# Sparse graph attention layer: stores on GpSimd's queue, four projections beside the first sort, adjacency work over 14 steps

**Trace summary.** How to read it: one execution, slowest core, us unless ns; L and a number is a source line. 1 busy time by engine, 2 the same in 40 slices (tenths; PEclk the granted TensorE clock), 3 DMA queues, 4 the chain that set the end, 5 groups by cost and what they waited for, 6 DMA issues and landing times.

```text
span 681.0 us, 8271 instructions
## 1 busy us (share of the span) xinstructions
PE 514.9 (76%) x2353; PEld 392.7 (58%) x2353; DVE 480.3 (71%) x1149; ACT 319.8 (47%) x673; POOL 333.0 (49%) x342
## 2 busy tenths in 40 slices
PE   2899999353455467878598797998999577999990
PEld 1565565242333355657486576776877455777880
DVE  7454666745878898898977999799855799960121
ACT  1534244236364254656474343564554534555641
POOL 6100000047650446885377087888888888621113
PEclk9899999787777687878798798998999788999995
DMA  8999999999999566778375034546553344300001
GB/s 232 355 406 404 372 404 401 371 318 418 409 418 378 226 224 266 265 235 288 143 270 163 9 117 115 155 128 180 153 166 97 108 144 125 94 23 16 17 16 48
DMA packets 55968, 147.76 MB, mean 217 GB/s; under 512 B 14781, under 2 KB 29885, under 8 KB 47729
## 3 DMA queue, kind: packets, MB, share of 16 engines
q1 hardware_dynamic: 36016, 92.05, 36.1%
q0 software_dynamic: 19904, 55.16, 25.3%
HBM read 141.32 MB, written 20.97 MB: 238 GB/s over the span
## 4 chain that ended last, share of the span: by engine, by line
DVE 44%; PE 38%; issue 7%; POOL 4%; DMA 2%; ACT 2%; POOLq 1%; DVEq 0%; ACTq 0%
PE bank L1231 9%; PE bank L1134 7%; PE bank L1218 6%; PE bank L1116 6%; DVE ring L958 6%; DVE score L939 5%; DVE ring L938 5%; DVE ring L962 4%; POOL ring L535 3%; PE bank L1118 3%; DMA ring<-rec_scratch,rec 2%; DVE words_left L788 2%; DVE ring L763 2%; PE bank L1198 2%; DVE words L792 2%
## 5 line engine op out<-in xcount | busy, mean ns | idle before, releaser
L535 POOL DMA_INDIRECT ring<-rec_scratch,rec x172 | 221.3, 1287 | 52.4 <-issue 52.4
L590 ACT ACTIVATE adj_b_sb<-adj_i_sb 128x2048 bf16<-128x2048 int32 x64 | 121.8, 1905 | 112.6 <-DMA adj_i_sb<-in_adj 98.3
L1218 PE MATMUL bank<-h1T,w_sb 128*128 128x256 f32 x512 | 123.8, 394 | 9.6 <-ACT uT L664 9.6
L1231 PE MATMUL bank<-w_sb,uT 128*128 128x256 f32 x512 | 126.0, 402 | 3.2 <-ACT uT L664 3.1
L531 POOL DMA_INDIRECT ring<-rec_scratch,rec x32 | 42.2, 1320 | 156.8 <-issue 145.2
L1218 PEld LDWEIGHTS bank<-h1T,w_sb 128*128 128x128 f32 x512 | 99.4, 199 | 27.3 <-issue 13.8
L1231 PEld LDWEIGHTS bank<-w_sb,uT 128*128 128x128 f32 x512 | 101.4, 203 | 20.1 <-ACT uT L664 5.5
L1134 PE MATMUL bank<-adj_b_sb,bit_diag 128*128 128x256 bf16 x512 | 80.3, 322 | 14.1 <-DVE adj_b_sb L779 14.1
L664 ACT ACTIVATE uT<-bank,b_sb 128x256 f32<-128x256 f32 x128 | 58.0, 474 | 69.1 <-PE bank L1218 69.1
L1134 PEld LDWEIGHTS bank<-adj_b_sb,bit_diag 128*128 128x128 bf16 x512 | 59.1, 116 | 31.5 <-issue 13.4
L1116 PE MATMUL bank<-early,ring 128*128 128x512 f32 x128 | 63.0, 616 | 18.0 <-DMA early<-in_bv 12.4
(11 more groups left out here) (135 smaller groups left out, 703.5 us busy)
## 6 DMA issues: line engine op xcount, KB each, us to landing
adj_i_sb<-in_adj SPq DMA_DIRECT2D x64, 1024.0 KB, 8.6
rec_scratch<-y_sb SPq DMA_DIRECT2D x12, 384.0 KB, 9.2
ring<-in_xT SPq DMA_DIRECT2D x32, 128.0 KB, 7.8
rec_scratch<-uT SPq DMA_DIRECT2D x10, 384.0 KB, 9.7
rec_scratch<-ring SPq DMA_DIRECT2D x10, 384.0 KB, 9.7
ring<-rec_scratch,rec POOLq DMA_INDIRECT x204, 4.7
rec_scratch<-in_x SPq DMA_DIRECT2D x8, 384.0 KB, 9.0
rec_scratch<-in_x SPq DMA_DIRECT2D x2, 512.0 KB, 10.9
```

Source lines behind the costliest of these rows:

```text
L535: pool.indirect_dma_start(ring[:, u + 2 + i, :], None, kv_rows, bass.IndirectOffsetOnAxis(rec[:, s, i:i + 1], 0), bounds_check=2 * N - 1, ...
L590: nc.scalar.activation(adj_b_sb[:, i % BB, :], adj_i_sb[:, i % AB, :], ACT.Square, accum_out=row_sum[:, t, half:half + 1]).then_inc(adj_ca ...
L1218: ins = nc.tensor.matmul(ff1_ps_at(u, f), w1_sb[:, k, f * P:(f + 1) * P], h1T[:, k, :], start=k == 0, stop=k == KD - 1)
L1231: nc.tensor.matmul(ff2_bank(u, i)[:, 0:D], uT[:, f, i * P:(i + 1) * P], w2_sb[:, f, :], start=f == 0, stop=False)
```

**Starting point.**

| | before |
|---|---|
| device time, median of 3 runs (lowest to highest) | 680.5 us (680.41 to 680.86) |
| the profiled execution's own time / its span | 682.82 us / 681.0 us |
| PE busy | 514.9 us (76%) |
| DVE busy | 480.3 us (71%) |
| ACT busy | 319.8 us (47%) |
| POOL busy | 333.0 us (49%) |
| DMA, moved in all and mean | 147.76 MB, 217 GB/s |
| chain that ended last, by engine | DVE 44%, PE 38%, issue 7%, POOL 4%, DMA 2% |

**Reference program.**

```python
mask = adj.astype(jnp.float32) + jnp.eye(n, dtype=jnp.float32)
q = (h @ Wq.T + bq).reshape(n, N_HEADS, D_K)      # k and v alike
scores = jnp.einsum('nhd,mhd->hnm', q, k) / jnp.sqrt(jnp.float32(D_K))
scores = jnp.where(mask[None, :, :] == 0, jnp.float32(-1000000000.0), scores)
attn = jax.nn.softmax(scores, axis=-1)
ctx = jnp.einsum('hnm,mhd->nhd', attn, v).reshape(n, D_MODEL)
h1 = _layer_norm(h + ctx @ Wo.T + bo, ln1_g, ln1_b)
ff = jax.nn.relu(h1 @ W1.T + b1) @ W2.T + b2
h2 = _layer_norm(h1 + ff, ln2_g, ln2_b)
```

**Patch.** Six things change together.

- The copies of x and the stores of q, k and v are issued by GpSimd on its own queue instead of by SyncE, whose queue keeps the loads.
- Of the 32 projections, 28 are spread over the ten steps of the prologue; the last four run beside the first sort, two ahead of count_classes and two behind place_rows.
- The 40 adjacency halves left after the prologue are spread over 14 steps in place of 13: (3, 3, 4, 3, 3, 3, 2, ...) in place of (4, 4, 4, 4, 3, 2, ...). The second sort's class_rows moves from step 4 to step 5, the third's from 13 to 14; gathers of the second group start at step 7 at the earliest in place of 6.
- The second group's sort, still in one step, has its banks changed from 3 and 1 to bank 4, the first group's from 3 and 1 to 6 and 7.
- Weights of the feed-forward part are loaded later, between adjacency halves, and waited for at ff1 under a semaphore of their own.
- The four small column vectors come in as 14 rows by GpSimd and are turned by one transpose on TensorE, instead of word by word.

```diff
-    LISTED = (0, 6, 17)
+    LISTED = (0, 7, 17)
...
-    JSTEP = [range(T * a // TG, T * (a + 1) // TG) for a in range(TG)]
+    LEFT = 4
+    JSTEP = [range((T - LEFT) * a // TG, (T - LEFT) * (a + 1) // TG) for a in range(TG)] + [range(T - LEFT, T)]
...
-    CASTS = (4,) * 4 + (3, 2, 3, 3, 2, 3, 2, 3, 3)
+    QUICK = 8
+
+    CASTS = (3, 3, 4, 3, 3, 3, 2, 3, 3, 2, 3, 3, 3, 2)
...
-            at, to = ((3, 1), (3, 1), (5, 5))[g]
+            at, to = ((6, 7), (4, 4), (5, 5))[g]
...
             for a in range(TG):
                 half_in(2 * a + 3)
-                x_copy(JSTEP[a])
-                if a >= 1:
-                    for j in JSTEP[a - 1]:
-                        rec_store(j)
                 half_in(2 * a + 4)
                 for j in JSTEP[a]:
                     xT_load(j + XB)
             half_in(2 * TG + 3)
-            for j in JSTEP[TG - 1]:
-                rec_store(j)
-            weights_in(consts_in, (wo_sb[:, :, :], woT), (w1_sb[:, :, :], w1T), (w2_sb[:, :, :], w2T))
-
-            for i in range(2 * TG + 4, 2 * (TG + AHEAD)):
+            weights_in(consts_in, (wo_sb[:, :, :], woT))
+            for i in range(2 * TG + 4, 2 * (TG + AHEAD) + AB):
                 half_in(i)
-            vectors_in(consts_in, (g2_sb[:, :], ln2_g), (be2_sb[:, :], ln2_b))
-            columns_in(consts_in, (b1_sb[:, :], b1), (g1_sb[:, :], ln1_g), (be1_sb[:, :], ln1_b), (b2_col[:, :], b2))
-            for i in range(2 * (TG + AHEAD), 2 * (TG + AHEAD) + AB):
+            weights_in(layers_in, (w1_sb[:, :, :], w1T))
+            half_in(2 * (TG + AHEAD) + AB)
+            weights_in(layers_in, (w2_sb[:, :, :], w2T))
+            vectors_in(layers_in, (g2_sb[:, :], ln2_g), (be2_sb[:, :], ln2_b))
+            for i in range(2 * (TG + AHEAD) + AB + 1, 2 * T):
                 half_in(i)
...
+            def x_copy(rows):
+
+                at = slice(rows[0] * P, (rows[-1] + 1) * P)
+                pool.dma_start(rec_dram[at, 0:D], x[at, :]).then_inc(x_out, 16)
+
+            def rec_store(j):
+                pool.wait_ge(kv_taken, j + 1)
+                pool.wait_ge(q_taken, j + 1)
+                pool.dma_start(rec_dram[j * P:(j + 1) * P, D:4 * D], rec_out_sb[j % JB]).then_inc(rec_out[j % JB], 16)
...
+            for dst, v in ((0, b1), (KF, ln1_g), (KF + KD, ln1_b), (KF + 2 * KD, b2)):
+                pool.dma_start(h1T[dst:dst + v.shape[0] // P, 0, 0:P], v.rearrange("(k p) -> k p", p=P)).then_inc(col_rows_in, 16)
+            for rows in JSTEP:
+                x_copy(rows)
+                for j in rows:
+                    rec_store(j)
...
             class_rows(0)
             spread_totals(0)
+            for j in JSTEP[TG][0:2]:
+                take_projection(j)
             rank_rows(0)
             turns(0)
+            for j in JSTEP[TG][2:]:
+                take_projection(j)
             take_lists(0)
...
             pe.wait_ge(consts_made, 2)
+            for j in JSTEP[TG][0:2]:
+                project(j)
             count_classes(0)
             place_rows(0)
+            for j in JSTEP[TG][2:]:
+                project(j)
             turn_lists(0)
+            pe.wait_ge(col_rows_in, 4 * 16)
+            pe.wait_ge(q_taken, T)
+            nc.tensor.transpose(bank[2][:, 0:KF + 3 * KD], col_rows, ident[0:KF + 3 * KD, 0:KF + 3 * KD]).then_inc(cols_ps, 1)
             for i in range(2 * TG, 2 * (TG + AHEAD)):
                 pack(i)
-            pe.wait_ge(consts_in, CONSTS_IN)
...
             def ff1(u, f):
+                pe.wait_ge(layers_in, LAYERS_IN)
                 pe.wait_ge(h1T_ready, (u + 1) * KD)
-                pe.wait_ge(rec_made, NG - 1)
+                pe.wait_ge(rec_made, 1)
...
                 if (g := sort_step.get(n - 1)) is not None:
                     count_classes(g)
-                    if n < FF_STEP:
+                    if n < QUICK:
                         place_rows(g)
                         turn_lists(g)
```

More of the change, by code:

```diff
@@ L147, in graph_attention_kernel @@
         be2_sb = sb("be2_sb", [P, D])
[L148 to L151, removed]
+        cols = sb("cols", [P, KF + 3 * KD])
+        b1_sb = cols[:, 0:KF]
+        g1_sb, be1_sb, b2_col = (cols[:, KF + i * KD:KF + (i + 1) * KD] for i in range(3))
         be1_b2 = sb("be1_b2", [P, KD])
@@ L218, in graph_attention_kernel @@
         uT = sb("uT", [P, KF, UNIT * P])
+        col_rows = h1T[0:KF + 3 * KD, 0, 0:P]
         rec_out_sb = [y_sb[:, 2 * b:2 * b + 2, :, :].rearrange("p u j n -> p (u j n)")[:, 0:3 * D] for b in range(2)] + \
@@ L238, in graph_attention_kernel @@
         consts_in = sem("consts_in")
+        layers_in = sem("layers_in")
         diag_in = sem("diag_in")
@@ L281, in graph_attention_kernel @@
         h1bT_ready = sem("h1bT_ready")
+        col_rows_in = sem("col_rows_in")
+        cols_ps = sem("cols_ps")
         be1_b2_made = sem("be1_b2_made")
@@ L295, in graph_attention_kernel @@
         QKV_IN = 6 * 16
-        CONSTS_IN = 3 * 16 + 3 * 16 + 4 * 16
+        CONSTS_IN = 2 * 16
+        LAYERS_IN = 2 * 16 + 2 * 16
         block = ctx.enter_context(nc.Block())
@@ L392, in vectors_in @@
                     sp.dma_start(dst, v.partition_broadcast(P)).then_inc(signal, 16)
[L394 to L397, removed]
             def half_in(i):
@@ L410, in xT_load @@
                       .then_inc(xT_in[j % XB], 16)
[L412 to L420, removed]
             xT_load(0)
@@ L454, in _ @@
                   .then_inc(diag_in, 16)
-            for i in range(2 * (TG + AHEAD) + AB, 2 * T):
-                half_in(i)
             def dense():
@@ L558, in _ @@
                 pool.wait_ge(rec_out[b], len(range(b, T, JB)) * 16)
-            pool.wait_ge(x_out, TG * 16)
+            pool.wait_ge(x_out, len(JSTEP) * 16)
             pool.wait_ge(ring_cleared, 1)
@@ L594, in _ @@
                 cast(i)
-            act.wait_ge(consts_in, CONSTS_IN)
             def keep_x(n):
@@ L646, in copy_h1 @@
             def copy_h1(u):
+                act.wait_ge(be1_b2_made, 1)
                 wait(act, ff1_ps, u * KF)
@@ L928, in _ @@
                 list_rows(t)
-            dve.wait_ge(consts_in, CONSTS_IN)
-            nc.vector.tensor_tensor(be1_b2[:, :], be1_sb[:, :], b2_col[:, :], ALU.add).then_inc(be1_b2_made, 1)
+            dve.wait_ge(cols_ps, 1)
+            link(nc.vector.tensor_copy(cols[:, :], bank[2][:, 0:KF + 3 * KD]))
+            nc.vector.tensor_tensor(be1_b2[:, :], be1_sb, b2_col, ALU.add).then_inc(be1_b2_made, 1)
             hold(0)
@@ L1011, in _ @@
                     first_sum(n - 3)
-                if (g := sort_step.get(n - 3)) is not None and n - 2 >= FF_STEP:
+                if (g := sort_step.get(n - 3)) is not None and n - 2 >= QUICK:
                     take_lists(g)
@@ L1025, in _ @@
                     spread_totals(g)
-                    if n < FF_STEP:
+                    if n < QUICK:
                         rank_rows(g)
                         turns(g)
-                if (g := sort_step.get(n - 2)) is not None and n - 1 >= FF_STEP:
+                if (g := sort_step.get(n - 2)) is not None and n - 1 >= QUICK:
                     rank_rows(g)
@@ L1037, in _ @@
                     sum_values(n - 1)
-                if (g := sort_step.get(n - 1)) is not None and n < FF_STEP:
+                if (g := sort_step.get(n - 1)) is not None and n < QUICK:
                     take_lists(g)
@@ L1142, in count_classes @@
                 pe.wait_ge(classed, g + 1)
-                if g == 0:
-                    pe.wait_ge(kv_taken, T)
-                    pe.wait_ge(q_taken, T)
                 pe.wait_ge(words_taken, FIRST[g] + SIZE[g])
@@ L1188, in turn_ctx @@
                 wait(pe, h_ready, n - 1)
+                if n == 1:
+                    pe.wait_ge(rec_made, 1)
                 for k in range(KD):
@@ L1195, in project_ctx @@
                 pe.wait_ge(attT_ready, n + 1)
+                pe.wait_ge(consts_in, CONSTS_IN)
                 nc.tensor.matmul(bank[6 + n % 2][:, D:2 * D], ones_row[:, :], bo_sb[0:1, :], start=True, stop=False)
@@ L1226, in ff2 @@
                 pe.wait_ge(h1bT_ready, u * KD + KD)
+                pe.wait_ge(rec_made, NG - 1)
                 if i and u >= LATE_UNIT:
@@ L1246, in sort_ended @@
             def sort_ended(n):
-                if n >= FF_STEP:
+                if n >= QUICK:
                     if (g := sort_step.get(n - 1)) is not None:
                         place_rows(g)
-                    if (g := sort_step.get(n - 2)) is not None:
+                    if (g := sort_step.get(n - 2)) is not None and n - 1 >= QUICK:
                         turn_lists(g)
```

**Estimate beforehand.** DMA was taken to hold the kernel until about 211 us, VectorE later. Terms: 8 (prologue) - 4 (sort) + 7 (fewer early halves) - 2 (later work), about 9 us less: 671 us, range 661 to 681.

**Effect.** The kernel now needs 1.5% less time.

| | before | changed |
|---|---|---|
| device time, median of 4 runs each on one chip (lowest to highest) | 680.68 us (680.41 to 682.48) | 670.13 us (669.84 to 672.1) |
| ratio to before, 95% interval | | 0.985 (0.9823 to 0.9877) |
| the profiled execution's own time / its span | 682.82 / 681.0 us | 670.2 / 668.5 us |

The account below looks back on a forecast made before the run.

Parts of the forecast that it names:

- What limits the prologue: Prologue: DMA holds it; four projections leaving take 7.7 us of traffic along, so the first sort starts about 8 us earlier.
- What the moved projections cost beside the sort: First sort's chain on VectorE: two more take_projections add some 2 us, within the 4 us given back in all.
- The last store as the gate of the first gather: Behind the first sort: the last store must land before any gather; part of the 4 us given back in all.
- Three halves fewer in the first four steps: First four steps: three 1 MB adjacency halves fewer, 7.6 us of full DMA, counted as 7 us less.
- The step of adjacency work at a heavy tile: Later steps: the extra adjacency step finds DMA room but VectorE nearly full, 2 us given back; list_rows may pile up at step 14.
- The prediction's way to a slower kernel: GpSimd's queue lands last stores late, first gather no earlier, list_rows piles onto step 14: about 685 us; slower at 0.14.
- GpSimd's queue, the constants and the banks: Second sort's new banks and column vectors: counted as nothing; GpSimd's queue had no term in the sum, only a slowdown risk.

**Why the prediction was right in its sum, and where its terms were off.**

The prediction said 671 us, range 661 to 681; 670.13 was measured. The main cause of the gain is two parts of the change that act in different stretches: the adjacency work spread over 14 steps instead of 13, and four of the 32 projections moved from the prologue beside the first sort. With both taken out and all else left as changed, the kernel took 682.15 us, no faster than before (680.7). With the spread taken out alone it took 676.04, with the projections put back alone 671.85. That the sum came out so near is in part luck: the prediction had 4 us from the moved projections and 5 from the spread, and behind both numbers stood wrong reasons or sizes that cancelled, as told below.

**What limits the prologue: wrong.** The prediction took the prologue to be held by DMA, since the DMA share was 1.0 there, priced the four projections by their bytes at 7.7 us, and let the sort start 8 us earlier; it named the 10 us of TensorE beside that but did not use them. (The price is high even by its own premise: it counts both the read and the write of the copy of x, 0.77 MB for a projection, while the 397 GB/s count a copied byte once: the copies and stores, moved to GpSimd's queue, took 16.8 MB off SyncE's, which is 4.2 MB of copies and 12.6 of stores. With 0.66 MB it is 6.6 us.) The last words came 13.05 us earlier. The pace shows why. VectorE takes the words of a pair of tiles at these times, in the kernel before:

```profile
68.85 0.75 DVE L785 MAX8 words<-bank 128x8 f32<-128x256 f32 x2
89.21 0.75 DVE L785 MAX8 words<-bank 128x8 f32<-128x256 f32 x2
109.56 0.76 DVE L785 MAX8 words<-bank 128x8 f32<-128x256 f32 x2
```

and in the changed one:

```profile
78.42 0.75 DVE L787 MAX8 words<-bank 128x8 f32<-128x256 f32 x2
98.76 0.75 DVE L787 MAX8 words<-bank 128x8 f32<-128x256 f32 x2
```

A pair with six projections takes 20.36 and 20.35 us before and 20.34 after, although DMA moved 378 and 397 GB/s in the two pairs before and 413 in the one after. The pair ahead of them in the kernel before (words at 45.92 us), with seven projections, takes 22.93 us, 2.57 more. That is TensorE's time: a projection is 1.72 + 0.86 = 2.58 us in the chain, six are 15.5 us, and the packing of four halves is most of the rest; one wait of 0.9 us for VectorE is in it too. Four projections fewer are 10.3 us. Most of the remaining 2.7 us stand at the words of the first pair already, taken at 40.89 us against 45.92: 5.03 us, of which one projection fewer is 2.58. In the kernel before, TensorE waited for VectorE ahead of the third projection and then ran it slowly:

```profile
21.24 2.77 PE L1116 MATMUL bank<-early,ring 128*128 128x512 f32 x4 [1.96 <-DVE y_sb L772]
23.80 1.91 PE L1118 MATMUL bank<-early,ring 128*128 128x256 f32 x4
```

With two projections ahead of the first packing instead of three, the wait there was 0.43 us. About 1.7 of the 2.7 us belong to this one execution: two other kernels with all 32 projections in the prologue had these words at 44.23 and 44.24 us. Between 16 and 46 us the granted clock was 0.94 in the kernel before and 1.00 in the changed one and in those two. With the four projections put back and the faster DMA kept (405 GB/s against 393 in the same stretch), the last words came at 123.83 us, as before at 123.82. The loads ran as far ahead as their buffers let them: from 46 to 125 us of the kernel before, SyncE's queue stood 26.2 us until projections freed buffers of x transposed (us in total, times, longest), at a DMA share of 1.03.

```profile
SPq L409 <- PE bank L1118: 26.2, 14, 3.3
```

The margin is small, though. In the changed kernel TensorE did wait for x transposed once, 1.23 us ahead of the projection at 100.87 us.

**What the moved projections cost beside the sort: mis-sized.** The prediction added 2 us to the sort for two more bias additions on VectorE. In the changed kernel those of all four moved projections run there. From the last words to the listed rows the kernel before took 124.62 to 143.07, 18.45 us, and the changed one 111.57 to 129.72, 18.15 us. So the net cost was nothing, where the prediction had 2 us. The first two additions put off the ranks by 1.0 us (2.27 us from the totals to the placing, 1.26 before), and TensorE, still at the last two projections, began to turn the lists 0.8 us late, which makes about the 2 us predicted, and as much came back in the matmuls that turn the lists. In the kernel before, those 20 matmuls ran after 11.8 us in which TensorE was busy 0.97 us:

```profile
126.00:137.80 11.80, 0.97 (x5) 0.43 (x5) 10.15 (x38) 2.09 (x3) 0.00 (x0) 0.59 0.93 304
137.80:143.10 5.30, 5.21 (x20) 4.94 (x20) 0.03 (x1) 1.64 (x1) 0.00 (x0) 0.63 0.93 368
```

In the changed kernel the projections run right ahead of them:

```profile
113.00:126.40 13.40, 10.41 (x31) 5.59 (x30) 12.61 (x44) 6.01 (x6) 1.08 (x2) 0.87 1.02 414
126.40:129.70 3.30, 3.30 (x23) 3.07 (x21) 1.20 (x3) 1.35 (x1) 1.98 (x30) 1.00 1.01 397
```

The granted clock was 0.63 in the one, a mix of the 1.2 and the 2.4 GHz level, and 1.00, the 2.4 GHz level, in the other; the same matmuls took 5.21 and 3.21 us. The Trainium skill, "TensorE: Matmul & The Clock Gate", Part 1: The HAM clock gate (the "warmup" mystery), says that the gate passes half the pulses to an idle array and all of them to a busy one; the traces agree, with 5.21 us after near-idleness and 3.21 us after projections.

**The last store as the gate of the first gather: right, but for the first tile alone.** The prediction gave back 4 us in all behind the sort, so a net 4 us at the first scored tile; 4.2 us was measured there (155.14 to 150.92). That it fits is luck: the sizes were 13 and 9 instead of 8 and 4. The lists were ready at 129.72 us, but the last store, issued at 128.26, landed 8.5 us later, and GpSimd issued its first gather at 138.06 us against 144.46 before. With the four projections put back the last store was out at 123.56 us, and the first gather, at 144.13, again followed the lists. By the second tile, when the stores no longer counted, the changed kernel was 10.0 us ahead, where the prediction carried 4 us on to the end.

**Three halves fewer in the first four steps: right in sign and size, the reason not borne out.** The prediction counted 7 us from them, as bytes taken off full DMA engines, and gave 2 back where the work lands later, so 5. Taking the spread out of the changed kernel cost 5.9 us; putting it alone into the kernel before took off 4.9. What VectorE waited for from the second tile to the ninth, before:

```profile
DVE words L785 <- PE bank L1138: 7.7, 4, 3.2
DVE ring L938 <- DMA ring<-rec_scratch,rec: 6.4, 1, 6.4
DVE total L846 <- PE bank L1149: 1.9, 1, 1.9
```

and changed (us in total, times, longest):

```profile
DVE adj_b_sb L781 <- ACT adj_b_sb L592: 5.6, 2, 2.9
DVE rec L883 <- PE bank L1171: 2.3, 1, 2.3
DVE words L787 <- PE bank L1145: 1.4, 1, 1.4
```

The waits for packed words fell from 7.7 to 1.4 us; with the spread taken out of the changed kernel they were back at 8.3 us. Three of the four before, 6.7 us, lie at the third to fifth tile, behind the steps with four halves, and what they waited for was TensorE, not a load. Here is the longest of them, in the kernel before:

```profile
190.78 0.69 PE L1190 MATMUL bank<-ident,ctx 128*128 128x128 f32 x2 [7.24 <-DVE ctx L966]
191.27 3.62 PE L1134 MATMUL bank<-adj_b_sb,bit_diag 128*128 128x256 bf16 x16
...
194.89 2.61 PE L1134 MATMUL bank<-adj_b_sb,bit_diag 128*128 128x256 bf16 x16
197.65 0.77 DVE L785 MAX8 words<-bank 128x8 f32<-128x256 f32 x2 [3.23 <-PE bank L1138]
```

TensorE sat 7.24 us until VectorE had the context of the tile, then packed both tiles of the pair at a granted clock of 0.60 (191.27 to 197.60 us), while VectorE waited; 16 of these matmuls took 1.91 us in the prologue at 1.00. In the changed kernel half of a pair was packed a step ahead (at 180.95 and 189.87 us for the words taken at 194.49), and VectorE did not wait there. The wait for gathered rows, 6.4 us before and 0.6 after, ends where the second tile starts, so it is part of the 10.0 us above and not of the spread.

The relief in these steps did not stay whole. Compared with the kernel that has only the spread taken out, VectorE was idle 5.1 us less from the second tile to the sixth (5.4 against 10.5), 4.2 us more from there to the ninth (waits for a cast, 2.9 us, and for the second sort's lists, 2.3), and 3.9 us less from the ninth to the 21st, 4.9 us less in all (35.6 against 40.5). How much of any of this goes through bytes was not isolated.

**The step of adjacency work at a heavy tile: did not decide.** The prediction's way to a slower kernel, stores landing late and listing piled on the heavy tile 14, reached 685 us. The store did land late, but at the heavy tile nothing was lost that lasted. Read from the starts of the tiles, the changed kernel is 22.8 us ahead at the seventh tile (tile 6) and 13.0 at tile 20; the difference is mostly work that had been put off and was still owed, not time lost: where both kernels have done the same work, the changed one is 10.0 us ahead at tile 1 and 13.0 at tile 20.

**GpSimd's queue, the constants and the banks, counted as nothing: right within the scatter.** With copies and stores on SyncE again the kernel took 670.63 us, with all constants loaded as before 671.32, against 670.13; the banks had no run of their own. With nothing but the queue changed, the stores landed in 7.2 to 8.0 us on GpSimd's queue and 9.6 to 10.5 on SyncE's, the loads of x transposed in 12.3 us against 10.6, and the 1 MB loads in 9.7 against 9.6. The Trainium skill, "DMA: Bandwidth & Descriptors", SWDGE vs HWDGE vs iDMA, says that inside a DMA engine the two kinds of queue are separate and served in turn. The landing times fit that, quicker for the stores and slower for the small loads; no row here shows the turns themselves.

**What stays open.** The two main parts overlap in the medians: the moved projections are worth 6.1 us without the spread and 1.7 with it, the spread 10.3 us without the moved projections and 5.9 with them. In the profiled executions they nearly add up (ends 1.8, 6.7, 7.9 and 12.8 us ahead of before), but the profiled one with the projections put back was the slowest of its five. The spread is also worth more with the queue, the constants and the banks as changed (10.3 us) than on the kernel before (4.9), so these three may be worth something beside the spread, 671.85 against 675.76 us, though nothing without it. No run tells why.

**What to carry to other kernels.**

A DMA share of 1.0 beside loads that run ahead did not mean here that DMA set the pace: take the repeat time of one round from the trace and see which engine's instructions fill it, and whether it shifts when GB/s does. An engine that idles through a serial section on another engine is the place for work from a full stage, and for TensorE it paid twice here, since the matmuls behind that work ran at a granted clock of 1.00 instead of 0.63. When two schedules are compared step by step, compare only at steps where both have done the same work, or deferred work is taken for gain and its payment for loss.

**What the runs showed that was not expected.**

- The same 20 matmuls (128x180 f32) took 5.21 us at a granted clock of 0.63 and 3.21 us at 1.00.
- DMA moved 393, 405 and 412 GB/s in the same stretch (46 to 106 us) of three kernels, at a share of 1.03 to 1.04; the first two, with equal TensorE work, reached the same point at 123.82 and 123.83 us.
- With the feed-forward weights loaded ahead of the first gathers instead of beside them, the first tile was scored at 144.58 us instead of 150.92, yet the kernel was not faster (671.32 against 670.13 us).
